# Splitting the special weights of the layer 2 experts in pieces of 512 columns on Pool

## The edit

Each special weight is cast and subtracted in pieces of `F` = 512 columns: the cast of one piece, its subtraction, then the next piece. The semaphore that TensorE waits for is still raised once, by the last subtraction.

```diff
     def pool_spec(self, pool, i, name):
         ...
         high, low = self.spec(name)
         a, b = SPEC[name]
         pool.wait_ge(self.s_sw[name], 16 * i + 16)
-        self.high += 1
-        gp.tensor_copy(high, k.ws2[:, a:b]).then_inc(self.s_wh, 1)
-        pool.wait_ge(self.s_wh, self.high)
-        gp.tensor_tensor(low, k.ws2[:, a:b], high.bitcast(F32), ALU.subtract).then_inc(self.s_wss, 1)
+        for c in range(0, b - a, F):
+            piece = slice(c, c + F)
+            self.high += 1
+            gp.tensor_copy(high[:, piece], k.ws2[:, a + c:a + c + F]).then_inc(self.s_wh, 1)
+            pool.wait_ge(self.s_wh, self.high)
+            i = gp.tensor_tensor(low[:, piece], k.ws2[:, a + c:a + c + F], high[:, piece].bitcast(F32), ALU.subtract)
+        i.then_inc(self.s_wss, 1)
```

## The computation

```python
# x: tokens x 128, F = 512 hidden columns; gelu exact; ln is a layer norm over F
h = gelu(x @ up_W[e] + up_b[e])                                 # every expert
# expert 0 of the group: one more product, a norm, gelu
h2 = gelu(ln(h @ spec0_W[i] + spec0_b[i]))                      # 512 x 512
# expert 1 of the group
t1 = gelu(h @ spec1a_W[i] + spec1a_b[i])                        # 512 x 256
h2 = ln(t1 @ spec1b_W[i] + spec1b_b[i])                         # 256 x 512
# expert 2 of the group
h2 = gelu(h @ spec2_W[i] + spec2_b[i])                          # 512 x 512
x += comb[:, e] * (h2 @ down_W[e] + down_b[e])                  # expert 3: h in place of h2
```

## Where the time went without the edit

| what | value |
|---|---|
| time, median of 3 (lowest to highest) | 1133.93 us (1132.63 to 1135.32) |
| the profiled execution's own time | 1134.9 us |
| its span | 1133.1 us |
| TensorE busy, share of span | 960.8 us, 85% |
| VectorE busy | 675.6 us, 60% |
| Pool busy | 239.0 us, 21% |
| experts of layer 2 | about 721 to 930 us |
| casts of the special weights (L1896), 8 | 1.04 us for 1024 columns, 1.90 to 1.98 us for 2048 |
| subtractions (L1898), 8 | 2.38 us for 1024 columns, 4.50 to 4.65 us for 2048 |
| granted TensorE clock, 732 to 738 us and 743 to 748 us | 1.00 and 0.50 of full speed |

### Its profile

The page is one execution under the profiler, slowest core; times in us unless marked ns, Lnnn a source line. Parts: engine busy times, 40 slices in busy tenths (PEclk is TensorE's granted clock), DMA queues, the critical chain, the costliest instruction groups (busy, mean ns, idle before and its releaser), DMA issues.

```text
span 1133.1 us, 16996 instructions
## 1 busy us (share of the span) xinstructions
PE 960.8 (85%) x5887; PEld 719.0 (63%) x5894; DVE 675.6 (60%) x2619; ACT 486.2 (43%) x1179; POOL 239.0 (21%) x245
## 2 busy tenths in 40 slices
PE   3536558999999979889998798889898999987998
PEld 2323226999665558845564465678787788864896
DVE  3989896321666652277576849577814568146434
ACT  2454444534455535556664646423423043232321
POOL 4444561232000011210003100422133010111211
PEclk9676667999999989999999899989999899976999
DMA  7000000222000037640000000001012000000793
GB/s 275 19 1 1 1 1 12 83 75 103 1 1 1 1 129 225 227 165 1 1 1 1 1 1 1 1 1 56 1 57 75 1 20 8 13 29 13 252 331 112
DMA packets 30339, 64.99 MB, mean 57 GB/s; under 512 B 2728, under 2 KB 18992, under 8 KB 29360
## 3 DMA queue, kind: packets, MB, share of 16 engines
q1 hardware_dynamic: 28208, 59.69, 15.5%
q0 software_dynamic: 1024, 2.10, 0.6%
q10 hardware_dynamic: 1024, 2.14, 0.5%
HBM read 58.15 MB, written 5.77 MB: 56 GB/s over the span
## 4 chain that ended last, share of the span: by engine, by line
PE 60%; DVE 20%; issue 6%; ACT 5%; POOL 5%; DMA 4%; SPq 0%; POOLq 0%; DVEq 0%; ACTq 0%
PE ps L875 16%; PE ps L935 5%; PE ps L1530 5%; PE ps L1992 4%; PE ps L1500 3%; PE ps L1516 3%; DVE a_negmax L1622 3%; PE ps L1485 3%; PE ps L1448 2%; PE ps L1546 2%; PE ps L1190 2%; PE ps L1465 2%; PE ps L1349 2%; DVE a_probs L1639 2%; PE ps L523 2%
## 5 line engine op out<-in xcount | busy, mean ns | idle before, releaser
L1573 ACT ACTIVATE a_probs<-ps,a_negmax 128x320 f32<-128x320 f32 x192 | 99.3, 524 | 89.1 <-DVE a_negmax L1622 89.1
L1622 DVE TENSOR_REDUCE a_negmax<-ps 128x2 f32<-128x640 f32 x96 | 77.7, 822 | 26.9 <-PE ps L1500 19.8
L1500 PE MATMUL ps<-a_k,a_q 64*128 64x320 f32 x384 | 71.7, 481 | 22.6 <-ACT a_probs L1573 22.6
L1530 PE MATMUL ps<-a_probsT,a_v 128*64 128x256 f32 (+1 forms) x576 | 80.8, 398 | 4.9 <-ACT a_oT L1589 4.6
L2004 ACT ACTIVATE f_h<-ps,vecs_sb 128x512 f32<-128x512 f32 x64 | 44.1, 689 | 91.2 <-PE ps L875 91.0
L1516 PE MATMUL ps<-consts_sb,a_probs 128*128 128x128 f32 x384 | 71.0, 287 | 4.5 <-DVE a_probs L1639 2.1
L1639 DVE TENSOR_SCALAR a_probs<-a_probs,a_sums 128x320 f32<-128x320 f32 x192 | 66.9, 391 | 3.4
L1500 PEld LDWEIGHTS ps<-a_k,a_q 64*128 64x128 f32 x384 | 32.7, 191 | 55.3 <-ACT a_probs L1573 42.2
L201 POOL TENSOR_SCALAR r<-mv 128x4 f32<-128x4 f32 x16 | 3.2, 202 | 295.1 <-DVE mv L192 294.8
L1516 PEld LDWEIGHTS ps<-consts_sb,a_probs 128*128 128x128 f32 x384 | 47.7, 146 | 26.9 <-ACT a_probsT L1581 20.8
L2109 DVE SCALAR_TENSOR_TENSOR x_res<-ps,r_comb,x_res 128x128 f32<-128x128 f32 x64 | 18.0, 344 | 74.3 <-PE ps L1992 74.3
(11 more groups left out here) (302 smaller groups left out, 2332.5 us busy)
## 6 DMA issues: line engine op xcount, KB each, us to landing
wf_sb<-wf_dram SPq DMA_DIRECT2D x24, 512.0 KB, 3.4
ws_sb<-wf_dram SPq DMA_DIRECT2D x16, 768.0 KB, 5.4
ws_sb<-wf_dram SPq DMA_DIRECT2D x22, 514.0 KB, 5.0
ws_sb<-ws_dram SPq DMA_DIRECT2D x4, 1024.0 KB, 6.3
wa_sb<-wf_dram SPq DMA_DIRECT2D x5, 768.0 KB, 6.4
routed_y<-wf_sb SPq DMA_DIRECT2D x8, 256.0 KB, 5.6
ws_sb<-ws_dram SPq DMA_DIRECT2D x4, 512.0 KB, 5.7
routed_x<-f_w_high SPq DMA_DIRECT2D x2, 704.0 KB, 11.8
```

The lines of the kernel that those rows point to most:

```text
L1500: k.nc.tensor.matmul(k.ps[:, m, 0:self.KEYS], k.aq[64 * hh:64 * hh + 64, j, qt * P:(qt + 1) * P], k.ak[64 * hh:64 * hh + 64, j, :], start= ...
L1530: mm = k.nc.tensor.matmul(k.ps[64 * hh:64 * hh + 64, 7, 0:S], k.av[0:r, c, h * 64:(h + 1) * 64], k.apt[0:r, j % 2, hh, c, :], start=(c == ...
L1573: k.nc.scalar.activation(k.ap[:, slot, :], k.ps[:, m, 0:self.KEYS], ACT.Exp, bias=k.anm[:, slot:slot + 1], scale=1.0, accum_out=k.asm[:, s ...
L1622: v.tensor_reduce(k.anm[:, slot:slot + 2], k.ps[:, banks, 0:self.KEYS], AX, ALU.max, negate=True).then_inc(self.s_mx, 2)
```

## On the chip

The edit saved 0.67% of the run time.

| | before | after |
|---|---|---|
| time, median of 20 | 1133.95 us | 1126.07 us |
| ratio, 95% interval | | 0.9933 (0.9913 to 0.9954) |
| profiled span | 1133.1 us | 1126.3 us |
| Pool busy | 239.0 us | 248.7 us |
| VectorE busy | 675.6 us | 666.4 us |

The kernel is 0.7% faster, 7.9 us by the medians. Pool is busy for 9.7 us more. VectorE's records shrink by 9.2 us in all, with the same 2619 instructions: a record of VectorE includes the time for which the operation is held by Pool.

A forecast was written before the change was run, and what follows sets the result against it. TensorE and VectorE were taken to bound the kernel, with Pool's long operations holding VectorE up. Gains of 4.3 + 5.5 + 4.3 + 1.4 = 15.5 us, taken as 14 us, gave 1120 us, range 1112 to 1128 us.

The forecast's parts named there:

- the terms for TensorE's waits: Waits of TensorE at 742 us and behind VectorE's own activation splits: 5.5, 4.3 and 1.4 us gained.
- The attention: At 618 us, four ends of Pool pieces come by about 622.7 us instead of 627.0 us: 4.3 us gained.
- The wait of 3.48 us near 742 us: TensorE's wait goes, and with it about 2 us of slow matmuls behind it: 5.5 us gained.
- The wait of 3.1 us near 796 us: Shorter wait behind VectorE's own activation splits, held up by Pool: goes with 1.2 us of slow clock, 4.3 us gained.
- The wait of 6.2 us near 880 us: Longer wait behind VectorE's own activation splits, eight VectorE operations needed, Pool's other work following: 1.4 us gained.
- Pool's cost: Pieces take Pool 7.9 us for 2048 columns against 6.5 us; some 6 us over eight splits, nearly all off the path.
- the two small terms of the second group: The two waits of 9.3 us together behind VectorE's own activation splits: 4.3 us and 1.4 us gained.
- The strongest case for a slower kernel: VectorE let through only when Pool has nothing queued: nothing gained, 6 us land on the path, 1140 us; slower 0.04.
- the 15.5 us of its sum: Gains on the path: 4.3 + 5.5 + 4.3 + 1.4 us; 14 us taken, as the next wait catches some.

## Review

### Why the direction was right and the gain half of what was forecast

**Main cause.** VectorE's casts, its tensor_scalar operations and its operations with two inputs in SBUF are held while Pool runs a cast or a subtraction from SBUF, and one gets in at each end of a Pool operation. Not all of VectorE is held: four MAX8 searches took 0.37 us in all within a Pool subtraction (738.57 us), and 0.38 us with Pool idle. Pool's casts and subtractions of 2048 columns (1.9 and 4.5 us) kept four small VectorE operations (xhat, in the attention) for 8.38 us, and four others near 740 us for 9.12 us, behind which TensorE stood idle for 3.48 us. Pieces of 512 (0.61 and 1.26 us) let them through in 3.88 and 3.77 us, and that wait went. Whole weights and pieces of 1024, 512 and 256 columns give 8.38, 6.88, 3.88 and 2.36 us for the xhat operations, and ratios of 1, 0.9946, 0.9933 and 0.9889, where the intervals of 1024 (0.9918 to 0.9973) and 512 overlap. With the same pieces in another order (all casts first), the four took 2.30 us, the time of the four casts beside them. The whole change measured 0.9933 (0.9913 to 0.9954), 7.9 us less by the medians (1126.07 us); the forecast was 1120 us, 14 us less. The mechanism was right; the terms for TensorE's waits were sized too large, as if nothing stood behind a wait that goes.

The Trainium skill, "SBUF — State Buffer", section "Who interferes with whom", has VectorE and GpSimd (Pool) share one port pair that an operation takes for its whole length, the other engine blocking fully; casts and tensor_scalar in their faster modes and VectorE operations with two SBUF inputs are among those that contend. The traces agree: the cast, the tensor_scalar and the two-input subtraction were held (2.13, 8.38 for four, and 5.66 us for two), while the addition that reads PSUM took 0.68 us at 736.07 us beside a running Pool subtraction (735.68 to 737.29 us).

**The attention: 4.3 us forecast, right.** The forecast had four ends of pieces come 4.3 us sooner. xhat became 4.5 us shorter, and the end of the attention moved by 4.15 us against the tile ahead of it. With only this weight in pieces the kernel took 1132.68 us against 1135.3 us, ratio 0.9973 (0.9951 to 0.9995), 3.1 us of 1135.3 us by the ratio. In its one trace a later VectorE addition arrived 0.04 us behind the start of a whole subtraction and was held for 5.00 us. VectorE had come there 1.6 us earlier than in the kernel before, behind products at a granted clock of 1.00 in place of 0.66; how often that happens is open.

**The wait of 3.48 us near 742 us with 2 us of slow clock: 5.5 us forecast.** The wait went, and the slow clock with it (granted 1.00 from 739 to 744 us). By the last row product of that expert 4.8 us were gained, a new wait of 1.09 us already taken off. Then 1.6 us were given back, so that 3.1 us stayed. Of the 1.6 us, 1.3 us went on transposes that took 3.29 us in place of 1.97 us, under a granted clock of 0.67 for 767 to 772 us, behind a wait as long as before (2.08 us). The same transposes took 2.77 to 3.60 us in all five other experiments, also in the one with only the attention's weight in pieces, which has nothing near them in pieces; only the trace before has 1.97 us. So pieces there are not needed for this loss. Whether the one trace before is typical stays open.

**The wait of 3.1 us near 796 us with 1.2 us of slow clock: 4.3 us forecast, 2.4 us measured.** This is the step that failed. The forecast let the wait vanish with the VectorE operations it was put down to. TensorE was released for its first two tiles in time, and then stood for 1.76 us before its third, for an addition that VectorE does only behind the splits of the next half, which Pool held too (a cast of 1.51 us, two subtractions of 2.80 us). And 2.4 us is the good case. With all but the first weight in pieces this wait was 2.74 us, with casts first 2.72 us, each with a granted clock of 0.57 over the 4 us behind it. In those two traces TensorE took 32.34 and 32.33 us for the products around this place, in the kernel before 32.39 us, and with the change 29.93 us. So pieces of 512 columns gained 2.4 us here in one trace and nothing in two: the gain hangs on how the two engines happen to meet.

**The wait of 6.2 us near 880 us: 1.4 us forecast, 0.8 us measured.** It fell to 5.41 us. With pieces of 256 it fell to 2.79 us, with another of 0.71 us behind it.

**Pool's cost: 7.9 us for 2048 columns, some 6 us over all eight splits, nearly all off the path.** Pool's busy time grew by 9.7 us. Beside VectorE's small operations in the attention that was right: 7.8 us from 622.38 us to 630.14 us. But holding works both ways: beside VectorE's operations of 128x512, Pool's casts took up to 1.08 us and its subtractions up to 1.62 us, and the split in the second group took 9.9 us (785.17 to 795.02 us). Ends of Pool operations thus stood further apart there than the forecast had them; how much of the two small terms of the second group that explains, no run shows apart. A part of the cost also lay on the path. Pool's splits of the first group ended at 743.62 us in place of 740.96 us and held four small operations of the router for 3.7 us in place of 0.75 us; VectorE so came late to the splits that TensorE needs next, and TensorE waited the 1.09 us. With pieces of 256 columns the same wait was 2.38 us.

**The rest.** The strongest case for a slower kernel, VectorE let through only when Pool has nothing queued, did not occur: the four xhat operations ended at 626.42 us, and Pool worked on until 632.13 us. The forecast of 1120 us kept 14 of the 15.5 us of its sum. The terms in the one pair of traces come to 10.5 us (the stretch from xhat to the second group's first special product fell from 261.03 to 250.53 us), and the medians to 7.9 us. The pair seems a favourable one, as the 2.4 us above came in one trace of three.

Not measured: a kernel in which Pool splits only the first 16 columns of each of these weights, which would show how much pieces could gain at most. A ratio of 0.984 was expected of it, and there is no result to set against that.

### What to carry to other kernels

Where Pool works beside VectorE on SBUF, look for VectorE records much longer than their usual time (8.38 us for four operations that take 1.1 us alone), and see whether their ends fall together with ends on Pool. If VectorE is on the path and Pool is not, cut Pool's operations in pieces, since VectorE then waits for a piece and no longer for the whole. Count one held operation for each end, let both engines stretch each other in the sum, and look which VectorE operations will meet the end of Pool's longer work. Price a removed wait only after reading what the same waiting engine needs next, as the next need is often held up by the same cause.

### What the runs showed of the hardware

- The turn is strict: with Pool's operations following one another without a pause over 0.1 us, VectorE still gets one operation in at each end, and Pool's next one follows. Four xhat operations beside four casts lasted 2.30 us, beside pairs of 256 columns 2.36 us.
- Pool pays too. These are Pool's operations of the last split of the second group in the kernel with pieces of 512, the first two rows free, the others beside VectorE's work on 128x512:

```profile
860.98 0.61 POOL L1898 CAST f_ws_high<-ws_sb 128x512 fp32r<-128x512 f32 x1 [0.51 <-DMA ws_sb<-ws_dram]
861.67 1.29 POOL L1900 TENSOR_TENSOR ws_sb_r<-ws_sb,f_ws_high 128x512 fp32r<-128x512 f32 x1
...
865.09 0.80 POOL L1898 CAST f_ws_high<-ws_sb 128x512 fp32r<-128x512 f32 x1
865.97 1.61 POOL L1900 TENSOR_TENSOR ws_sb_r<-ws_sb,f_ws_high 128x512 fp32r<-128x512 f32 x1
```

  A VectorE operation let in at an end adds 0.2 to 0.3 us to the Pool operation behind it here, and up to 0.5 us elsewhere (a cast of 1.08 us at 787.15 us, against 0.61 us).
- After the same wait of 2.08 us ahead of the same transposes, the granted clock over the next 5 us stayed at 1.00 in one trace and was 0.66 in six others. The length of the wait before it does not tell alone what the clock does.
